# Rows of C for VectorE's products, brought into PSUM by ScalarE copies instead of a TensorE selection

### What is the reference?

```python
ssm_p = h @ W_x
ts, Bmat, C = jnp.split(ssm_p, [DTR, DTR + DST], axis=-1)     # 64, 16, 16 columns
dt = jax.nn.softplus(ts @ W_dt + b_dt)
dA = jnp.exp(dt[..., None] * A)
dBu = dt[..., None] * Bmat[:, :, None, :] * h[..., None]
# state = dA * state + dBu over the 64 positions; y = sum over the states of state * C
y = _ssm(dA, dBu, C)
y = (y + h * D) * jax.nn.silu(gate)
...
x = _layernorm(x + y @ W_out)
x = _layernorm(x + cross_attention(x, ctx_1024))              # 16 heads of 8
x = _layernorm(x + jnp.tanh(x @ weight @ aux_weight1 @ aux_weight2 + bias))
```

### Which lines change?

The split of the steps between GpSimd and VectorE stays. `c_rep` grows from two to four places and all four are spread by DMA. For each pair of steps whose product is VectorE's, ScalarE copies the 128x512 place into the PSUM bank, behind the exponentials of the pair's first step. The selection matmul, its matrix `selc` and the two VectorE instructions that build it go away.

```diff
-    POOL_PAIRS = (0, 2, 4, 6)
-    C_PLACES = sorted({pair % NQ for pair in POOL_PAIRS})
+    POOL_C = (0, 1, 4, 5, 8, 9, 12, 13)
     def by_pool(n):
-        return n // 2 in POOL_PAIRS
+        return n in POOL_C
...
+    C_PAIRS = [p for p in range(STEPS // 2) if not (by_pool(2 * p) and by_pool(2 * p + 1))]
...
-        c_rep = sb("c_rep", [P, len(C_PLACES), R])
+        c_rep = sb("c_rep", [P, NQ, R])
...
-            def load_c(place, group):
-                q = C_PLACES[place]
-                last = max(pair for pair in POOL_PAIRS if pair % NQ == q)
+            def load_c(q, group):
                 if group > 0:
-                    sp.wait_ge(cs_pool, (group - 1) * POOL_STEPS + products(2 * last + 2, True))
-                spread_states(c_rep[:, place, :], NS + N4 * q, group, c_loaded[place])
+                    wait(sp, cs_pool, (group - 1) * POOL_STEPS + products(2 * (q + NQ) + 2, True))
+                    wait(sp, c_ready, (group - 1) * len(C_PAIRS) + sum(p <= q + NQ for p in C_PAIRS))
+                spread_states(c_rep[:, q, :], NS + N4 * q, group, c_loaded[q])
...
                     for q in (2, 3):
                         spread_states(b_rep[:, q, :], N4 * q, k, b_loaded[q])
-                    load_c(1, k)
+                    load_c(2, k)
...
                     spread_channels(u_rep, u_rows, k, 1, u_loaded[1])
+                    load_c(3, k)
...
                     load_c(0, k + 1)
+                    load_c(1, k + 1)
...
                 for n in range(STEPS):
-                    if "S" in kk and n % 2 == 0 and not by_pool(n):
-                        wait(pe, cs_ready, k * DVE_STEPS + products(n, False))
-                        mm(ps[:, C_BANK, :], selc[:, step_of(n)[1], :], ssp[0:SSP, par, :], start=True,
-                           stop=True).then_inc(c_ready, 1)
...
+                def copy_c(pair):
+                    act.wait_ge(c_loaded[pair % NQ], (k + 1) * N4 * 16)
+                    wait(act, cs_ready, k * DVE_STEPS + products(2 * pair, False))
+                    A(ps[:, C_BANK, :], c_rep[:, pair % NQ, :], ACT.Copy).then_inc(c_ready, 1)
...
                     if "S" in kk:
                         exp_da(m)
+                    if "S" in kk and m % 2 == 0 and m // 2 in C_PAIRS:
+                        copy_c(m // 2)
...
-            const(V.memset(selc[:, :, :], 0.0))
...
-            const(V.tensor_copy(selc[DTR:SSP, :, :].rearrange("p q (i c) -> p (q i) c", c=C32),
-                                ident[DTR:SSP, DTR + NS:SSP].unsqueeze(2).to_broadcast([2 * NS, NS, C32])))
```

More of the change, by code:

```diff
@@ L154, in decoder_layer @@
         identb = sb("identb", [P, P], BF16)
-        selc = sb("selc", [SSP, NQ, P])
         ysel = sb("ysel", [P, C32])
@@ L237, in decoder_layer @@
         b_loaded = [sem(f"b{q}_loaded") for q in range(NQ)]
-        c_loaded = [sem(f"c{i}_loaded") for i in C_PLACES]
+        c_loaded = [sem(f"c{i}_loaded") for i in range(NQ)]
         dt_loaded = [sem(f"dt_half{i}_loaded") for i in range(NH2)]
@@ L400, in _ @@
                     load_c(0, 0)
+                    load_c(1, 0)
                     sp.wait_ge(bank_read[bank_of("dt1", k)], read("dt1", k))
@@ L648, in products_of @@
                 def products_of(pair, group):
[L650 to L654, removed]
+                    for by in {by_pool(2 * pair), by_pool(2 * pair + 1)}:
+                        if by:
+                            pe.wait_ge(cs_pool, group * POOL_STEPS + products(2 * pair + 2, True))
+                        else:
+                            pe.wait_ge(cs_ready, group * DVE_STEPS + products(2 * pair + 2, False))
                 if k >= G:
@@ L673, in iteration @@
                     for pair in range(HALF - 1):
-                        if "S" in kk and n == 2 * pair + (3 if by_pool(2 * pair) else 2):
+                        if "S" in kk and n == 2 * pair + (3 if by_pool(2 * pair + 1) else 2):
                             products_of(pair, k)
@@ L1068, in times_c @@
                     dve.wait_ge(scanned, (k * STEPS + n + 1) * 2)
-                    dve.wait_ge(c_ready, k * (DVE_STEPS // 2) + products(n, False) // 2 + 1)
+                    dve.wait_ge(c_ready, k * len(C_PAIRS) + C_PAIRS.index(n // 2) + 1)
                     both = st[:, states(k, n), :].rearrange("p (c r) -> p c r", c=2)
@@ L1274, in times_c @@
                     pair = n // 2
-                    place = C_PLACES.index(pair % NQ)
-                    if n % 2 == 0:
-                        pool.wait_ge(c_loaded[place], (k + 1) * N4 * 16)
+                    pool.wait_ge(c_loaded[pair % NQ], (k + 1) * N4 * 16)
                     both = st[:, states(k, n), :].rearrange("p (c r) -> p c r", c=2)
                     Q.tensor_tensor(both, both,
-                                    c_rep[:, place, :].unsqueeze(1).to_broadcast([P, 2, R]), ALU.mult).then_inc(cs_pool, 1)
+                                    c_rep[:, pair % NQ, :].unsqueeze(1).to_broadcast([P, 2, R]), ALU.mult).then_inc(cs_pool, 1)
                 def step_input(c, group):
@@ L1326 @@
 ACT_CONSTS = 10
-DVE_SSP, DVE_TAPS, DVE_CONV, DVE_CONSTS = 4, 8, 17, 40
+DVE_SSP, DVE_TAPS, DVE_CONV, DVE_CONSTS = 4, 8, 17, 38
 _INS = ["x", "ctx_1024", "mask_1x1xSxS2_ik0", "L0_attn_W_in", "L0_attn_conv_w", "L0_attn_conv_b", "L0_attn_W_x",
```

### Where does the old version spend its time?

How to read it: one execution, slowest core, us unless ns; L and a number is a source line. 1 busy time by engine, 2 the same in 40 slices (tenths; PEclk the granted TensorE clock), 3 DMA queues, 4 the chain that set the end, 5 groups by cost and what they waited for, 6 DMA issues and landing times. The chain is left out here.

```text
span 1134.5 us, 18716 instructions
## 1 busy us (share of the span) xinstructions
PE 901.7 (79%) x6412; PEld 431.8 (38%) x6412; DVE 1029.4 (91%) x1466; ACT 736.0 (65%) x1211; POOL 1020.4 (90%) x584
## 2 busy tenths in 40 slices
PE   5767797888878788887978888787888878786883
PEld 2212243344434334443434344343433434333352
DVE  4688999999999999999999999999999999999951
ACT  3354757658685766867676776867577585856562
POOL 3799999999999999999999999999999999999712
PEclk9768999998999999999999999999999999979896
DMA  4944654744637484553638457253746537274000
GB/s 122 223 114 110 139 124 107 169 94 113 146 82 156 87 194 97 142 134 85 149 73 199 92 145 147 80 139 72 200 92 177 114 87 159 70 159 88 11 19 19
DMA packets 121936, 134.17 MB, mean 118 GB/s; under 512 B 33553, under 2 KB 67826, under 8 KB 121842
## 3 DMA queue, kind: packets, MB, share of 16 engines
q1 hardware_dynamic: 121842, 132.97, 50.6%
HBM read 106.70 MB, written 22.02 MB: 113 GB/s over the span
## 5 line engine op out<-in xcount | busy, mean ns | idle before, releaser
L1064 DVE TENSOR_TENSOR_SCAN st<-ps,dbu 128x512 f32<-128x512 f32 x512 | 594.2, 1205 | 30.1 <-POOL dbu L1269 10.2
L1269 POOL TENSOR_TENSOR dbu<-u_rep,b_rep 128x1024 f32<-128x1024 f32 x256 | 600.3, 2364 | 9.6 <-DMA u_rep<-u_rows 9.6
L744 ACT ACTIVATE ps<-dt_rep,a_rep 128x504 f32<-128x504 f32 x512 | 344.7, 683 | 190.2 <-DVE st L1064 185.8
L1279 POOL TENSOR_TENSOR st<-st,c_rep 128x1024 f32<-128x1024 f32 x128 | 302.6, 2364 | 27.6 <-DVE st L1064 27.6
L544 PE MATMUL ps<-st,ysel 128*32 128x512 f32 x1024 | 158.0, 695 | 78.8 <-DVE st L1071 51.0
L1071 DVE TENSOR_TENSOR st<-st,ps 128x1024 f32<-128x1024 f32 x128 | 155.5, 1215 | 1.9
L565 PE MATMUL ps<-xTp,w_conv 128*128 128x512 f32 x256 | 128.8, 628 | 21.0 <-DVE att L1051 18.0
L764 ACT ACTIVATE pr<-pr 128x1024 f32<-128x1024 f32 x64 | 67.5, 1055 | 74.5 <-DVE pr L1040 74.1
L514 PE MATMUL ps<-ident,pr 128*128 128x128 f32 x512 | 70.5, 282 | 46.6 <-ACT pr L764 45.9
L514 PEld LDWEIGHTS ps<-ident,pr 128*128 128x128 f32 x512 | 57.4, 144 | 88.9 <-issue 86.9
L527 PEld LDWEIGHTS ps<-v_bd,prT 128*64 128x64 f32 x2048 | 65.7, 139 | 52.2 <-issue 39.8
(11 more groups left out here) (125 smaller groups left out, 1133.1 us busy)
## 6 DMA issues: line engine op xcount, KB each, us to landing
dt_rep<-dt_rows SPq DMA_DIRECT2D x124, 256.0 KB, 4.8
u_rep<-u_rows SPq DMA_DIRECT2D x124, 256.0 KB, 7.3
b_rep<-bc_rows SPq DMA_DIRECT2D x256, 64.0 KB, 4.8
dt_rows<-dt SPq DMA_DIRECT2D x32, 256.0 KB, 2.5
u_rows<-u SPq DMA_DIRECT2D x32, 256.0 KB, 3.2
c_rep<-bc_rows SPq DMA_DIRECT2D x128, 64.0 KB, 4.2
x_in<-in_x_dram SPq DMA_DIRECT2D x16, 256.0 KB, 3.1
ctx_in<-in_ctx_dram SPq DMA_DIRECT2D x16, 256.0 KB, 6.6
```

The source lines that it names most:

```text
L744: A(batches(da[:, c, :])[:, :, 1:], batches(dt_rep[:, first + c, :])[:, :, 1:], ACT.Exp, scale=a_rep[:, first + c, q:q + 1]).then_inc(exp_ ...
L1064: V.tensor_tensor_scan(st[:, states(k, n), c * R:(c + 1) * R], da[:, c, :], dbu[:, (k * STEPS + n) % NDB, c * R:(c + 1) * R], 0.0, ALU.mul ...
L1269: Q.tensor_tensor(dbu[:, (group * STEPS + n) % NDB, :].rearrange("p (c r) -> p c r", c=2), u_rep[:, first:first + 2, :], b_rep[:, q, :].un ...
L1279: Q.tensor_tensor(both, both, c_rep[:, place, :].unsqueeze(1).to_broadcast([P, 2, R]), ALU.mult).then_inc(cs_pool, 1)
```

### How fast was the old version?

| what | value |
|---|---|
| median of 3 executions | 1138.17 us (1132.63 to 1138.94) |
| profiled execution, its own time | 1136.27 us |
| span of its trace | 1134.5 us |
| VectorE (DVE) busy | 1029.4 us, 91% |
| GpSimd (POOL) busy | 1020.4 us, 90% |
| TensorE (PE) busy | 901.7 us, 79% |
| ScalarE (ACT) busy | 736.0 us, 65% |
| DMA, share of 16 engines | 50.6% on the main queue, 132.97 MB |
| `c_rep` loads | 128 issues of 64 KB, 4.2 us from issue to landing |

### What was predicted before the run?

The prediction took VectorE and GpSimd together to bound the steady groups. From 1138.2 us it subtracted 1 and 1 and added 2, giving 1138 us, no measurable change, with a range of 1127 to 1149 us.

### Faster or slower?

Slower: a run takes 1.6% more time than it did.

The change makes the kernel slower. Its median is 1154.76 us (4 executions, 1150.49 to 1159.55) against 1137.08 us (4 executions, 1132.63 to 1138.94), a ratio of 1.0162 with a 95% interval of 1.013 to 1.0194: about 18 us. The profiled execution has a span of 1149.5 us, 15.0 us above the 1134.5 us of before. The forecast was 1138 us with a range of 1127 to 1149 us.

A forecast was written before the change was run, and what follows sets the result against it.

The forecast's parts named there:

- VectorE and GpSimd together bound the kernel: In the sixteen steady groups, these two engines set the time: 96.4 and 96.1 us busy in a 100 us stretch.
- Four copies per group of 0.58 us, three in idle time and the one behind step 10 hidden: ScalarE copies behind exponentials of steps 2, 6, 10, 14: 2.3 us per group, 37 us in all, expected hidden.
- Eight more row spreads per group find DMA engines busy half of the time: In each group's DMA loads, eight added row spreads were expected to fit, with the engines busy half of the time.
- Removed from TensorE 66.6 us, credited with at most 2 to 4 us: Dropping 128 recorded selection matmuls, 4.2 us per group, was expected to save nearly nothing, at most 2 to 4 us.
- The reason given: VectorE's scans idled only 30.1 us in the whole run, most of it waiting for GpSimd's inputs, not TensorE.
- The sum, 1138.2 - 1 - 1 + 2: Whole-kernel total of 1138 us, no change to be measured; within 0.5% was given a chance of 0.45.
- The strongest way to slower: ScalarE's unbroken stretch is just in time; every group pays one copy, 9.3 us, giving 1147 us; slower by over 0.5%: 0.31.

### Why was the prediction wrong?

**The main cause.** The kernel lost 18 us (1137.08 to 1154.76 us) through two new waits that stand close together in each group and partly cover each other. The larger: the fourth of the four places of C is issued behind 2 MB of dt and u rows and 12 us of issuing key loads, and ScalarE, which now copies it in step 6, stood 28.5 us waiting for it. The second: without the selection matmuls TensorE pauses longer (2.40 instead of 1.54 us at step 4), its clock fell behind the pause, and its next results came late. Three runs show it:

- With only the late load moved to the top of the group, the ratio to the kernel before was 1.0082, after 1.0162 for the change.
- With only four matmuls put back, each a repetition of one that TensorE makes anyway, it was 1.0131, not to be told from the change.
- With both it was 0.9985 (1135.35 us), though ScalarE still made all 64 copies.

Step 4 is not quite all of the second: with the load early and only the matmul ahead of that pause put back, its clock stayed up in 13 of 14 groups, and the ratio was 1.0041 (1.0015 to 1.0067). Where the rest sits is open.

So the load's place is worth 1.5 per cent or 17 us once the matmuls are there, and the matmuls 1.0 per cent or 11 us once the load is early. The two do not add up, as the late rows also make TensorE pause: with the matmuls put back, its wait for the query projection was 42.3 us in all with the late load and 2.3 us with the early one, and the granted clock of the 800 us from 200 us on was 0.94 and 0.97.

The steps of the prediction:

- VectorE and GpSimd together bound the kernel. Right. Their work did not change (1031.2 against 1029.4 us, 1020.2 against 1020.4 us), and all that was lost is idle time of theirs.
- Four copies per group of 0.58 us, three in idle time and the one behind step 10 hidden. Right in size, and no cost was found: they took 590 ns each, 37.7 us in all, and the kernel that makes them with both waits repaired is as fast as the one that makes none.
- Eight more row spreads per group find DMA engines busy half of the time. This is the step that failed. The traffic is free within 0.3 per cent: the eight spreads alone, added to the kernel before with nobody waiting for them, left it at a ratio of 1.0003 (0.9975 to 1.003). But the half is a mean over 100 us. At the place where the list issues the fourth place of C the share was 1.03 for 10 us, because eight loads of 256 KB had just been issued. The sum priced the copy's duration and took its operand's arrival for granted, and ScalarE waited 28.5 us for it. The diff had the place of the issue (behind the u rows), and the first reader is step 6.
- Removed from TensorE 66.6 us, credited with at most 2 to 4 us. This failed too, in its sign: the credit was a loss. The reason given was a misreading: VectorE's scans idled 30.1 us, and only 10.2 us of that, a third and not most, stood for GpSimd's inputs; and the scans' row leaves out VectorE's other waits, such as 11.6 us for results of TensorE that a norm reads. An engine off the bound was taken to be harmless when it gets less to do. TensorE's busy time fell only by 32.1 us, since its clock fell from 0.97 to 0.93 of full speed as the mean of the 800 us from 200 us on. ScalarE's wait for the transposed attention output grew from 9.6 to 29.7 us, and with it two waits of VectorE. The Trainium skill, page "TensorE: Matmul & The Clock Gate", section "Loop structure matters more than you think", says that the loop nest determines whether matmuls stay warm. Step 4 agrees in this: the same matmuls took 1.96 us before and 2.86 to 3.65 us in 12 of 14 groups after, with nothing changed but what stood around them.
- The sum, 1138.2 - 1 - 1 + 2. It takes 1 us for TensorE where the text says up to 4, and no row or sentence is given for the 2 us on the other side. What it lacks is any term for an arrival or for the clock.
- The strongest way to slower, 1147 us by one copy per group in full. The mechanism did not occur, and the time lies above it. The range up to 1149 us held only what the copies could cost.

That moving the load gave back half, and putting the matmuls back without it nearly nothing, is the same fact seen twice. At step 6 the landing of the rows sets when ScalarE goes on. Coming earlier only waits longer (28.5 us became 47.5 us when step 4 was repaired), and once that wait is gone TensorE's lateness still stands behind it.

### What carries over to other kernels?

When an operand changes its source, price its arrival as well as the instruction: find where the list issues the load, what was issued just before it, and which step reads it first. A mean DMA share says nothing of that moment.

Taking work from an engine that is off the bound is not free when that work filled a pause. Look in its timeline at the pauses next to the removed instruction, and at the duration of the same instruction behind pauses of various lengths.

When two repairs each give little, try them together before either is dismissed: here 0.80 and 0.31 per cent alone were 1.77 per cent as a pair.

### What did the runs show of the hardware?

Useless matmuls made the kernel faster. With the fourth load of C moved to the top of the group, four more 128x512 matmuls per group, whose results are overwritten, raised TensorE's busy time from 876.8 to 892.8 us and its granted clock from 0.93 to 0.97 (mean of the 800 us from 200 us on), and brought the kernel from 1149.04 to 1135.35 us.

Short pauses were enough for the clock to fall. At step 4 it fell behind most pauses of 1.85 to 2.64 us, and behind those of 1.26 to 1.78 us it stayed up, but for one of 1.62 us. The pause alone does not decide: in one run, of three pauses of 2.11 to 2.12 us in this place, two had no fall behind them and one had (3.37 instead of 1.96 us for the same matmuls).

A load of 256 KB in four parts, issued right behind 2 MB, was waited for until 9.9 us after its first issue, with all DMA engines busy (share 1.03, 209 GB/s); the median landing of such a part had been 4.2 us.
